# Gathering eight node tiles inside the attention, spreading the node steps anew, and starting gathers inside the borders of a two-layer graph network on one core

## The chip, the cores and the metric

The kernel runs on one core of one Trainium2 chip. The metric is the device time of one execution in microseconds (us). It is lower when better.

## The reference, cut to what matters

There are 10,000 nodes with 512 features and 2,500 edges. The first layer is an attention over the edges, the second two graph convolutions.

```python
origin, destination = (edge_index[0], edge_index[1])
x_norm = _layernorm(x, ln_g, ln_b)
q, k, v = (x_norm @ W + b for each)            # scores per edge and head, softmax by origin
values = jax.ops.segment_sum(att[:, :, None] * v[destination], origin, num_segments=N)
x1 = _layernorm(x + (x + (values @ W1 + b1) @ W2 + b2))
# twice, with W0_1, W1_1, b1 and then W0_2, W1_2, b2:
self_term = diag[:, None] * (x @ W0)
neigh = segment_sum(edge_vals[:, None] * (x @ W1)[edge_src], edge_dst)
h = relu(self_term + neigh + b)
out = _layernorm(x1 + (h2 + x1) * 0.5)
```

A node that is the origin of no edge gets no values: its `x1` is `layernorm(x + half_c)` with a constant row `half_c`. A node that is the destination of no edge gets no `neigh`. So most nodes are plain rows through dense products.

## The kernel before, in words

Each product of 512 by 512 weights is made of 12 matmuls (`product`, L190): both sides are split into a high and a low part, four chunks of 128 each, and `transpose_tile` (L181) turns a tile of rows in four transposes ahead of it. The node list `node_of` holds 7,500 plain nodes in 59 tiles of 128 (`MID`); the first 39 (`FREE`) touch no edge at all. The edges are 20 tiles of 125 (`ET`).

The program is a row of blocks with a barrier between them. The attention block (L1062 to L1506) goes through the 20 edge tiles, and its GpSimd queue does small work in certain tiles: field look-ups, row sends, and in tiles 8 to 11 `later_weights`, which loads a half of one weight matrix (512 KB) into `later_w`, casts it to the high part and subtracts for the low part. Tiles 8 and 9 do this for `dense2_w`, tiles 10 and 11 for `conv2_w`.

The last block holds five stages and a tail, and every engine goes through them in the same written order:

- `sums(sum1)`: for each of 20 edge tiles GpSimd gathers a tile of `z_rows` into one of six buffers `g`, TensorE adds it up by destination (L2300), ScalarE carries the last row into the next tile (L2052), VectorE adds the bias (L2164, tile `res`), and SyncE stores it.
- `bridge1`, `hidden` (per edge tile: a gather of `neigh1`, VectorE's add L2182, transposes, one product with `conv2_w`), `bridge2`, `sums(sum2)` (as `sum1`), `bridge3`.
- `rest`: 40 tiles of rows that touch edges, each with a gather of `neigh`, an add `r_h`, one product and a scattering send to `out` (L2015).

Between them go the node steps. Step k does, on each engine, one part of each of several node tiles: GpSimd gathers rows of x for tile k+7 (`fetch_x`, L1580) and their four fields (`fetch_fields`, L1564), adds `half_c` for tile k+4 (`add`, L1586), and sends finished tile k-3 (L1592). VectorE and ScalarE normalize tile k+3 (L1674, L1680, L1623, L1687, L1692, L1633), TensorE transposes tile k+2 and k-1 and multiplies tile k (`dense1`) and k-2 (`dense2`). Steps up to about k = 41 are full; from there on a step has one product only. A wait for the send of tile k-3 stands last in GpSimd's step, so its queue moves on only when ScalarE has finished that tile.

`STEPS` says which steps each stage has, and `share` spreads them over its 20 edge tiles. Before, `sum1` has steps -7 to 13, `bridge1` 14 and 15, `hidden` 16 to 26, `bridge2` 27 and 28, `sum2` 29 to 52, `bridge3` 53 to 59. At the border from `sum1` to `hidden`, GpSimd does both bridge steps, waits that all sums are stored, and then issues the first three gathers of `hidden`. At the border from `hidden` to `sum2` it does both bridge steps, waits for the stored rows, and then issues the first five gathers of `sum2`.

## Time and profile before

| what | value |
|---|---|
| three timed runs | 1204.1, 1208.08 (median), 1211.77 us |
| the profiled execution | 1205.97 us, its span 1204.2 us |
| mean granted TensorE clock (1 is 2.4 GHz) | 0.944 |
| TensorE matmul busy | 1044.3 us, 87% of the span |
| VectorE, ScalarE, GpSimd busy | 780.5, 547.1, 774.1 us |
| attention ends, last block begins | 543.7, 547.0 us |
| `sum1`, `hidden`, `sum2` (from the first `res` or transpose of each) | 555.1, 703.5, 871.6 us |
| ScalarE's first tile fill for `rest` | 1019.0 us |

Times in the profile count from the start of the span. A row of the timeline gives start, duration, engine, line of the kernel, operation, output and input, and in brackets how long the engine was idle before it and what ended that. A wait row gives the waiting instruction, what it waited for, the sum in us, how many times, and the longest.

### The profile page before, as it was taken

What the parts mean: (1) busy time and instruction counts of PE and PEld (TensorE: products, weight loads), DVE (VectorE), ACT (ScalarE), POOL (GpSimd) and SP (SyncE); (2) the same over time, 40 slices, a digit from 0 to 9 for tenths busy, and PEclk for the clock granted to TensorE, in tenths of its full rate; (3) what the DMA queues carried; (4) which work ended last, traced back from release to release, by engine and by line L of the source; (5) the groups of instructions that cost most, each with busy time, mean ns of one, the idle gap of its engine ahead of it and who ended that gap; (6) DMA issues with size and microseconds to landing.
All of it is one profiled execution on the core that took longest, in us unless ns stands there. A gap on an engine that the chain in (4) does not pass through costs nothing. (4 is left out here: it accounts for less than half of the span.)

```text
span 1204.2 us, 15603 instructions
## 1 busy us (share of the span) xinstructions
PE 1044.3 (87%) x4756; PEld 799.2 (66%) x4756; DVE 780.5 (65%) x1811; ACT 547.1 (45%) x914; POOL 774.1 (64%) x757
## 2 busy tenths in 40 slices
PE   4698988966599999995799979999799899999983
PEld 2486776745478878871577757777577667776762
DVE  7766666647766676632677845555477766688874
ACT  3455555623244444431444533443344445577652
POOL 6268888733777856746866656655665575488872
PEclk9799999978699999995899989999899999999997
DMA  8522222110343345316654322222343476666781
GB/s 257 180 68 66 78 78 77 45 34 33 77 65 104 81 132 158 94 53 201 189 166 150 114 74 91 82 86 83 113 131 127 161 243 232 219 179 221 242 271 68
DMA packets 91702, 154.28 MB, mean 128 GB/s; under 512 B 36562, under 2 KB 36812, under 8 KB 91370
## 3 DMA queue, kind: packets, MB, share of 16 engines
q0 software_dynamic: 37200, 79.00, 22.4%
q1 hardware_dynamic: 53056, 71.79, 18.0%
q10 hardware_dynamic: 1364, 2.50, 0.8%
q8 instruction: 39, 0.64, 0.2%
q14 instruction: 43, 0.35, 0.1%
HBM read 102.07 MB, written 67.95 MB: 141 GB/s over the span
## 5 line engine op out<-in xcount | busy, mean ns | idle before, releaser
L190 PE MATMUL n_mm<-w_slot_hi,n_hi 128*128 128x512 f32 (+2 forms) x276 | 115.0, 417 | 1.2 <-DVE n_lo L2202 1.1
L1592 POOL DMA_INDIRECT out<-n_s,node_of x39 | 39.9, 1024 | 108.3 <-ACT n_s L1661 65.6
L190 PE MATMUL n_mm<-w_slot_lo,n_hi 128*128 128x512 f32 (+2 forms) x276 | 109.2, 396 | 0.0
L190 PE MATMUL n_mm<-w_slot_hi,n_lo 128*128 128x512 f32 (+2 forms) x276 | 109.0, 395 | 0.0
L330 ACT ACTIVATE waste<-key_row,key_col 125x2500 bf16<-125x2500 f32 x40 | 94.7, 2367 | 5.7 <-PEq L160 5.7
L297 POOL DMA_INDIRECT order<-node_i,place_i x79 | 78.0, 988 | 24.1 <-issue 24.1
L190 PE MATMUL n_mm<-w_dense_hi,n_hi 128*128 128x512 f32 x196 | 90.1, 460 | 2.6 <-DVE n_h L1715 2.6
L190 PE MATMUL n_mm<-w_dense_lo,n_hi 128*128 128x512 f32 x196 | 78.4, 400 | 0.0
L190 PE MATMUL n_mm<-w_dense_hi,n_lo 128*128 128x512 f32 x196 | 78.1, 398 | 0.0
L1586 POOL TENSOR_TENSOR n_xs<-n_xs,half_c 128x512 f32<-128x512 f32 (+1 forms) x59 | 76.3, 1294 | 2.3 <-DMA n_xs<-in_x,node_of 1.0
L1580 POOL DMA_INDIRECT n_xs<-in_x,node_of x59 | 59.5, 1009 | 17.1 <-issue 16.8
L2164 DVE SCALAR_TENSOR_TENSOR res<-dst_sum,neigh_b 126x512 f32<-126x512 f32 x40 | 27.6, 691 | 63.1 <-issue 32.8
L266 POOL DMA_INDIRECT xg<-in_x,edge_i x40 | 44.9, 1121 | 35.9 <-issue 34.0
L1633 ACT ACTIVATE n_x<-n_xs,n_rs 128x512 f32<-128x512 f32 (+1 forms) x59 | 48.1, 816 | 32.5 <-DVE n_rs L1692 32.5
L1959 POOL DMA_INDIRECT g_pair<-z_rows,dplace x40 | 43.3, 1083 | 28.0 <-issue 27.7
L1623 ACT ACTIVATE n_rs<-n_mv,eps 128x1 f32<-128x1 f32 (+1 forms) x59 | 17.3, 293 | 96.4 <-DVE n_mv L1680 96.1
L1698 DVE TENSOR_TENSOR n_lo<-n_tp,n_hi 128x512 fp32r<-128x512 f32 (+1 forms) x59 | 40.6, 688 | 31.2 <-ACT n_hi L1641 30.2
L2300 PE MATMUL dst_sum<-g_pair,dst_match 126*126 126x512 f32 x80 | 50.2, 713 | 11.5 <-ACT g_pair L2049 7.1
L190 PEld LDWEIGHTS n_mm<-w_slot_hi,n_lo 128*128 128x128 f32 (+2 forms) x276 | 51.5, 186 | 13.0
L190 PEld LDWEIGHTS n_mm<-w_slot_hi,n_hi 128*128 128x128 f32 (+2 forms) x276 | 51.6, 187 | 11.6 <-DVE n_lo L2202 1.9
L190 PEld LDWEIGHTS n_mm<-w_slot_lo,n_hi 128*128 128x128 f32 (+2 forms) x276 | 51.8, 188 | 9.6
L190 PE MATMUL p_q<-w_query_hi,p_hi 128*125 128x512 f32 x80 | 34.6, 432 | 23.5 <-DVE p_lo L391 16.7
(399 smaller groups left out, 3346.1 us busy)
## 6 DMA issues: line engine op xcount, KB each, us to landing
neigh<-res SPq DMA_DIRECT2D x60, 256.0 KB, 2.9
x_src<-x SPq DMA_DIRECT2D x20, 256.0 KB, 2.2
z_rows<-z SPq DMA_DIRECT2D x20, 256.0 KB, 2.9
z_rows<-res SPq DMA_DIRECT2D x20, 256.0 KB, 2.4
n_xs<-x_src SPq DMA_DIRECT2D x20, 256.0 KB, 3.9
x_mid<-n_x SPq DMA_DIRECT2D x19, 256.0 KB, 2.4
m_mid<-n_h SPq DMA_DIRECT2D x19, 256.0 KB, 2.7
n_xs<-x_mid SPq DMA_DIRECT2D x19, 256.0 KB, 3.1
```

The source lines that it names most:

```text
L190: last = nc.tensor.matmul(bank[0:m, :], a[:, k, 0:m], b[:, k, :], start=(n == 0), stop=(n == 3 * KC - 1))
L266: pool.indirect_dma_start(xg[j][b4][:, :], None, x, bass.IndirectOffsetOnAxis(ap=edge_i[:, j, a.t:a.t + 1], axis=0), bounds_check=bound["N ...
L297: pool.indirect_dma_start(order, bass.IndirectOffsetOnAxis(ap=place_i[:, t:t + 1], axis=0), node_i[:, t:t + 1], None, bounds_check=bound[" ...
L330: nc.scalar.activation(waste[:, j, :], key_row[:, j, :], ACT.Sign, scale=-1.0, bias=key_col[:, j, bass.ds(a.t, 1)], accum_out=sums[:, j, b ...
L1580: self.pool.indirect_dma_start(xs[b][0:m, :], None, x, bass.IndirectOffsetOnAxis(ap=node_of[0:m, c:c + 1], axis=0), bounds_check=self.node ...
L1586: nc.gpsimd.tensor_tensor(xs[b][0:m, :], xs[b][0:m, :], half_c[0:m, :], ALU.add).then_inc(n_y, 1)
L1592: self.pool.indirect_dma_start(out, bass.IndirectOffsetOnAxis(ap=node_of[0:m, c:c + 1], axis=0), s2[c % NS][0:m, :], None, bounds_check=se ...
L1633: nc.scalar.activation(x1s[c % 8][0:m, :], xs[c % NX][0:m, :], ACT.Identity, scale=rs[0][b][0:m, 1:2], bias=rs[0][b][0:m, 2:3])\
L1698: nc.vector.tensor_tensor(lo1[b][:, :, 0:m], chunks(tp1[:, :], m), hi1[b][:, :, 0:m].bitcast(F32), ALU.subtract)\
L1959: pool.indirect_dma_start(g[b][0:TC, :], None, z_rows if s.first else z2_rows, bass.IndirectOffsetOnAxis(ap=dplace[:, 2, t:t + 1], axis=0) ...
L2164: nc.vector.scalar_tensor_tensor(res[b][0:TC, :], sum_ps[t % NSUM][0:TC, :], 1.0 if s.first else 1.0 / 3.0, neigh_b[0:TC, s.c0:s.c0 + D], ...
L2300: nc.tensor.matmul(sum_ps[b][0:TC, :], match[t], g[bg][0:TC, :], start=True, stop=True).then_inc(s.sum, 1)
```

## The change

1. The eight buffers `xs`, their semaphores and `later_w` are allocated ahead of the attention. In the attention's tiles 11 to 14 GpSimd gathers the rows of x of node tiles 0 to 7, two a tile (`early_x`), after a wait for the node list; in tile 15 it adds `half_c` to four of them (`early_add`).
2. `later_weights` for `conv2_w` leaves the attention's tiles 10 and 11. Its two slices are loaded by SyncE in `sum1`'s tiles 3 and 9, cast on ScalarE and subtracted on VectorE in tiles 6 and 12 (`W_AT`). TensorE waits for both ahead of `hidden`.
3. Three node steps, -3 to -1, stand ahead of `sums(sum1)` on every engine; GpSimd issues the first five gathers of `sum1` ahead of them. Steps are spread as 0 to 18 in `sum1`, 19 and 20 in `bridge1`, 21 to 30 in `hidden`, 31 and 32 in `bridge2`, 33 to 52 in `sum2`; `bridge3` is as before.
4. In both borders GpSimd issues the first gathers of the next stage (three of `hidden`, five of `sum2`) after the first bridge step, not after the second.
5. `fetch_fields` goes two tiles ahead and not seven. `fetch_x` and `add` leave out the tiles done in the attention.

```diff
+        NX, EARLY_X, EARLY_ADD = 8, 8, 4
+        xs = [whole.enter_context(nc.sbuf_tensor(f"n_xs{b}", [P, D], F32)) for b in range(NX)]
+                def early_x(c):
+                    alone(pool)
+                    pool.indirect_dma_start(xs[c][:, :], None, x, bass.IndirectOffsetOnAxis(ap=node_of[:, c:c + 1], axis=0),
+                                            bounds_check=bound["N"], oob_is_err=False).then_inc(n_x[c], 16)
+                def early_add(c):
+                    pool.wait_ge(n_x[c], 16)
+                    nc.gpsimd.tensor_tensor(xs[c][:, :], xs[c][:, :], half_c[:, :], ALU.add).then_inc(n_y, 1)
...
+                    if a.c == 11:
+                        pool.wait_ge(a_order, 32)
+                    if 11 <= a.c < 15:
+                        early_x(2 * (a.c - 11))
+                        early_x(2 * (a.c - 11) + 1)
+                    if a.c == 15:
+                        for c in range(EARLY_ADD):
+                            early_add(c)
...
                         copy_keys()
-                        later_weights(2, w12g, conv2_w, 0)
-                    if a.c == 11:
-                        later_weights(3, w12g, conv2_w, 2)
...
-        FIRST, END = -7, MID + 1
-        STEPS = dict(sum1=(FIRST, 14), bridge1=(14, 16), hidden=(16, 27), bridge2=(27, 29), sum2=(29, 53), bridge3=(53, END))
+        FIRST, END = -3, MID + 1
+        STEPS = dict(start=(FIRST, 0), sum1=(0, 19), bridge1=(19, 21), hidden=(21, 31), bridge2=(31, 33), sum2=(33, 53), bridge3=(53, END))
...
-                node(self.fetch_fields, k + 7, FREE)
-                node(self.fetch_x, k + 7)
-                node(self.add, k + 4)
+                node(self.fetch_fields, k + 2, FREE)
+                if k + 7 >= EARLY_X:
+                    node(self.fetch_x, k + 7)
+                if k + 4 >= EARLY_ADD:
+                    node(self.add, k + 4)
...
+                        if s.first and t in (W_AT[0] - 3, W_AT[1] - 3):
+                            i = W_AT.index(t + 3)
+                            if i:
+                                sp.wait_ge(w_lo, i)
+                            sp.dma_start(later_w[:, :, :], weight_rows(w12g)[:, 2 * i:2 * i + 2, :]).then_inc(w_in, 16)
...
+                for t in range(NG - 1):
+                    fetch_sum(sum1, t)
+                for k in range(*STEPS["start"]):
+                    nodes.step(k)
                 sums(sum1)
                 for k in range(*STEPS["bridge1"]):
                     nodes.step(k)
-                sum1.wait_stored(pool)
+                    if k == STEPS["bridge1"][0]:
+                        sum1.wait_stored(pool)
+                        for t in range(3):
+                            fetch_h(t)
                 hidden()
                 for k in range(*STEPS["bridge2"]):
                     nodes.step(k)
-                pool.wait_ge(h_pre, ET)
-                for b in range(2):
-                    pool.wait_ge(h_store[b], 16 * (ET // 2))
+                    if k == STEPS["bridge2"][0]:
+                        pool.wait_ge(h_pre, ET)
+                        for b in range(2):
+                            pool.wait_ge(h_store[b], 16 * (ET // 2))
+                        for t in range(NG - 1):
+                            fetch_sum(sum2, t)
...
+                    if s.first:
+                        for k in range(*STEPS["start"]):
+                            nodes_scalar(act, k)
...
+                        if s.first and t in W_AT:
+                            i = W_AT.index(t)
+                            act.wait_ge(w_in, 16 * i + 16)
+                            nc.scalar.activation(conv2_w[0][:, 2 * i:2 * i + 2, :], later_w[:, :, :], ACT.Copy).then_inc(w_hi, 1)
...
+                        if s.first and t in W_AT:
+                            i = W_AT.index(t)
+                            dve.wait_ge(w_hi, i + 1)
+                            nc.vector.tensor_tensor(conv2_w[1][:, 2 * i:2 * i + 2, :], later_w[:, :, :],
+                                                    conv2_w[0][:, 2 * i:2 * i + 2, :].bitcast(F32), ALU.subtract).then_inc(w_lo, 1)
```

## Rows read from the trace of the kernel before

**Rows 1.** Stretches: window, its us, busy us of PE, PEld, DVE, ACT, POOL, clock, DMA share, GB/s.

```profile
547.00:560.00 13.00, 8.24 (x13) 2.85 (x13) 5.59 (x12) 1.80 (x3) 9.56 (x9) 0.50 0.61 166
...
860.00:880.00 20.00, 12.92 (x47) 9.14 (x46) 7.03 (x19) 6.37 (x12) 12.25 (x12) 0.74 0.45 129
```

**Rows 2.** Waits of TensorE: us in total, times, longest.

```profile
PE dst_sum L2300 <- ACT g_pair L2049: 7.1, 1, 7.1
```

**Rows 3.** Timeline of VectorE and TensorE in `sum1`.

```profile
555.09 0.69 DVE L2164 SCALAR_TENSOR_TENSOR res<-dst_sum,neigh_b 126x512 f32<-126x512 f32 x1 [2.48 <-ACT g_pair L2052]
...
566.88 0.69 DVE L2164 SCALAR_TENSOR_TENSOR res<-dst_sum,neigh_b 126x512 f32<-126x512 f32 x1 [1.96 <-PE dst_sum L2300]
571.79 0.69 DVE L1674 BATCH_NORM_STATS2 n_st<-n_xs 128x6 f32<-128x512 f32 x1 [4.22 <-POOL n_xs L1586]
...
574.44 1.11 PE L181 MATMUL n_tp<-ident,n_x 128*128 128x128 f32 x4 [5.37 <-ACT n_x L1633]
...
602.85 0.69 DVE L2164 SCALAR_TENSOR_TENSOR res<-dst_sum,neigh_b 126x512 f32<-126x512 f32 x1 [1.19 <-ACT g_pair L2052]
...
610.72 0.69 DVE L2164 SCALAR_TENSOR_TENSOR res<-dst_sum,neigh_b 126x512 f32<-126x512 f32 x1 [1.10 <-issue]
```

**Rows 4.** Timeline of GpSimd early in `sum1`.

```profile
580.87 1.28 POOL L1586 TENSOR_TENSOR n_xs<-n_xs,half_c 128x512 f32<-128x512 f32 x1
```

**Rows 5.** Timeline of VectorE at the border from `sum1` to `hidden`.

```profile
672.12 0.68 DVE L2164 SCALAR_TENSOR_TENSOR res<-dst_sum,neigh_b 126x512 f32<-126x512 f32 x1
...
695.97 0.20 DVE L1759 TENSOR_SCALAR n_rs<-n_mv,n_rs 128x1 f32<-128x1 f32 x1
...
702.67 0.69 DVE L2182 TENSOR_TENSOR res<-m_all,g_pair 125x512 f32<-125x512 f32 x1 [6.50 <-DMA g_pair<-neigh,in_place]
```

**Rows 6.** Timeline of GpSimd at both borders.

```profile
692.09 1.03 POOL L1592 DMA_INDIRECT out<-n_s,node_of  x1 [1.16 <-ACT n_s L1661]
...
699.46 1.02 POOL L1978 DMA_INDIRECT g_pair<-neigh,in_place  x1 [0.31 <-issue]
...
856.48 1.02 POOL L1592 DMA_INDIRECT out<-n_s,node_of  x1 [1.82 <-ACT n_s L1661]
...
864.29 1.09 POOL L1959 DMA_INDIRECT g_pair<-z_rows,dplace  x1 [0.31 <-issue]
```

**Rows 7.** Timeline of TensorE in `hidden`: first matmuls of two neighbouring node steps.

```profile
747.06 0.48 PE L190 MATMUL n_mm<-w_dense_hi,n_hi 128*128 128x512 f32 x1
...
760.76 0.48 PE L190 MATMUL n_mm<-w_dense_hi,n_hi 128*128 128x512 f32 x1
```

**Rows 8.** Timeline of VectorE in `sum2`: tiles 0, 9, 10, 17, 18, 19.

```profile
871.57 0.69 DVE L2164 SCALAR_TENSOR_TENSOR res<-dst_sum,neigh_b 126x512 f32<-126x512 f32 x1 [10.29 <-ACT g_pair L2052]
...
949.28 0.69 DVE L2164 SCALAR_TENSOR_TENSOR res<-dst_sum,neigh_b 126x512 f32<-126x512 f32 x1 [1.42 <-issue]
...
965.21 0.69 DVE L2164 SCALAR_TENSOR_TENSOR res<-dst_sum,neigh_b 126x512 f32<-126x512 f32 x1 [2.01 <-ACT g_pair L2052]
...
1004.03 0.69 DVE L2164 SCALAR_TENSOR_TENSOR res<-dst_sum,neigh_b 126x512 f32<-126x512 f32 x1 [1.42 <-issue]
...
1008.68 0.69 DVE L2164 SCALAR_TENSOR_TENSOR res<-dst_sum,neigh_b 126x512 f32<-126x512 f32 x1 [1.42 <-issue]
...
1011.84 0.68 DVE L2164 SCALAR_TENSOR_TENSOR res<-dst_sum,neigh_b 126x512 f32<-126x512 f32 x1
```

**Rows 9.** Timeline of GpSimd and VectorE in the attention.

```profile
427.12 0.82 POOL L1215 DMA_DIRECT2D later_w<-in_L_gnn_W  x1
...
433.24 2.40 POOL L1219 TENSOR_TENSOR w_slot_lo<-later_w,w_slot_hi 128x1024 fp32r<-128x1024 f32 x1
434.07 1.66 DVE L1356 TENSOR_SCALAR match<-m_all,src_fields 125x125 fp32r<-125x125 f32 x1
...
455.71 0.28 DVE L1356 TENSOR_SCALAR match<-m_all,src_fields 125x125 fp32r<-125x125 f32 x1
...
503.22 1.01 POOL L1162 DMA_INDIRECT xrow<-in_x,node_src  x1 [0.31 <-issue]
```

More of the change, by code:

```diff
@@ L1031, in build @@
         TC = T + 1
-        conv2_w = [whole.enter_context(nc.sbuf_tensor(f"w_conv2_{p}", [P, KC, D], F32R)) for p in ("hi", "lo")]
+        NX, EARLY_X, EARLY_ADD = 8, 8, 4
+        xs = [whole.enter_context(nc.sbuf_tensor(f"n_xs{b}", [P, D], F32)) for b in range(NX)]
+        n_x = [nc.alloc_semaphore(f"n_x_buf{b}") for b in range(NX)]
+        n_y = nc.alloc_semaphore("n_y")
+        later_w = whole.enter_context(nc.sbuf_tensor("later_w", [P, 2, D], F32))
         dcol = whole.enter_context(nc.sbuf_tensor("dcol", [TC, ET, 4], F32))
@@ L1509, in build @@
         sb, ps = holder(whole)
-        NX, NS = 8, 3
-        xs = [sb(f"n_xs{b}", [P, D]) for b in range(NX)]
+        NS = 3
+        conv2_w = [sb(f"w_conv2_{p}", [P, KC, D], F32R) for p in ("hi", "lo")]
         x1s = [sb(f"n_x1_{b}", [P, D]) for b in range(8)]
@@ L1950, in _, with fetch_sum @@
                 nodes = NodePool(pool)
-                def sums(s):
-                    def fetch(t):
-                        b = t % NG
-                        if t >= NG:
-                            pool.wait_ge(s.sum, t - NG + 1)
-                            pool.wait_ge(s.g[b], 16 * (t // NG))
-                        alone(pool)
-                        pool.indirect_dma_start(g[b][0:TC, :], None, z_rows if s.first else z2_rows,
-                                                bass.IndirectOffsetOnAxis(ap=dplace[:, 2, t:t + 1], axis=0),
-                                                bounds_check=bound["E"], oob_is_err=False).then_inc(s.g[b], 16)
-                    for t in range(NG - 1):
-                        fetch(t)
+                def fetch_sum(s, t):
+                    b = t % NG
+                    if t >= NG:
+                        pool.wait_ge(s.sum, t - NG + 1)
+                        pool.wait_ge(s.g[b], 16 * (t // NG))
+                    alone(pool)
+                    pool.indirect_dma_start(g[b][0:TC, :], None, z_rows if s.first else z2_rows,
+                                            bass.IndirectOffsetOnAxis(ap=dplace[:, 2, t:t + 1], axis=0),
+                                            bounds_check=bound["E"], oob_is_err=False).then_inc(s.g[b], 16)
@@ L1965, in sums, with fetch_h @@
+                def sums(s):
                     for t in range(ET):
                         if t + NG - 1 < ET:
[L1967 removed]
+                            fetch_sum(s, t + NG - 1)
                         for k in share(*s.steps, t, ET):
                             nodes.step(k)
[L1971 to L1982 removed]
+                def fetch_h(t):
+                    b4 = t % 4
+                    if t >= 4:
+                        pool.wait_ge(h_nb[b4], 16 * (t // 4))
+                    pool.wait_ge(h_fill, t + 1)
+                    alone(pool)
+                    pool.indirect_dma_start(hnb[b4][:, :], None, neigh1, bass.IndirectOffsetOnAxis(ap=in_place[:, t:t + 1], axis=0),
+                                            bounds_check=bound["E"], oob_is_err=False).then_inc(h_nb[b4], 16)
@@ L2271, in _ @@
                     prepare(t)
+                for k in range(*STEPS["start"]):
+                    nodes_vector(dve, k)
                 sums(sum1)
@@ L2360, in _ @@
                     keys(t)
+                for k in range(*STEPS["start"]):
+                    nodes_tensor(pe, k)
                 sums(sum1)
```

23 lines of the change are left out of this document (7 added, 16 removed).

## The prediction, made before the change was run

> **What bounds the kernel now.** I read the busy table by stretches first: TensorE is full nearly everywhere from 400 to 1040 us, but in the first stretch of the last block it works 8.24 of 13 us with the clock at 0.50, and around the second border 12.92 of 20 us at a mean clock of 0.74 [rows 1]. So there are three holes: the start of `sum1` and two borders. The waits of TensorE name the last one: 7.1 us for ScalarE's first carry of `sum2` [rows 2], which itself waited for a gather. Then the timelines, engine by engine.
>
> Start of `sum1`: sum tiles 0 to 4 run alone, 2.95 us apart ((566.88 - 555.09)/4), and the first node tile is normalized at 571.79, because VectorE stood 4.22 us for GpSimd's add [rows 3]. GpSimd has a gather, a field gather, a row gather and an add (1.28 us) in each tile and never waits there [rows 4]; that comes to 5.2 us a tile. The first step with everything in it (k = 3) follows the `res` at 602.85, in tile 10; from there a tile with a full step takes 7.87 us [rows 3].
>
> What sets those 7.87 us is not TensorE (24 matmuls 0.233 us apart, four-part transposes and the sum are about 7.3) but a circle: VectorE waits 1.10 us ahead of each `res` [rows 3] for the carry, which ScalarE does only after the normalizations of the step. Without a sum tile a step is TensorE's, about 6.5 us. In `hidden` two tiles and one step take 13.70 us (760.76 - 747.06) [rows 7], and TensorE is nearly full there. In the tail `rest` the chain of waits runs along GpSimd's adds and sends. The change leaves it alone, so it should move as a block.
>
> **Milestones instead of a list of savings.** Every stage is bound differently, so I rebuild the time of each stage's end with the new spread. All times are of the profiled execution; its own time is 1205.97 us, 1.8 more than its span, and 2.1 under the median of the three timed runs.
>
> *Attention.* Two weight blocks go: each is 8.5 us of GpSimd's queue (427.12 to 435.64) [rows 9], and the two for `conv2_w` took 8.2 and 9.7, 17.9 together. Eight gathers of 1.01 + 0.3 us come (10.5) and four adds of 1.28 + 0.18 (5.8), in all 16.3. GpSimd's last row gather of the block starts at 503.22 [rows 9]; the value it waits for (`u` of tile 16) was ready at 501.3, so the queue can't come out earlier by more than 2 us, and 20 look-ups of 1.3 follow, ending at 530.6, 13 us ahead of the block's end. So the new work costs nothing. Without this cover (if the queue got all 16.3 us later) the barrier would come about 6 us late. The wait for the node list has behind it the row gathers of the attention; the list was asked for in tile 2, so the wait should be empty.
>
> Here a rule of the Trainium skill bears on the change (SBUF — State Buffer, the section "SBUF: two separate sides"). First the row: VectorE's `match` takes 0.28 us at 455.71 but 1.66 at 434.07, and it ends at 435.7 with GpSimd's subtraction (433.24 + 2.40) [rows 9]. The page says that the two engines share a pair of ports as an exclusive lock, and that whoever comes second stands still for the whole instruction, also a VectorE operation with two SBUF inputs against a GpSimd one that reads SBUF. By that rule the trace agrees, and the new subtractions on VectorE can each stand behind an add of 1.28 us; the sum by the page would be 2.6 us worse than with the rule left out.
>
> *Start.* The first three `match` tiles are ready at 551.6 in both kernels. Now three steps come first. The chain of one row of statistics to its transposed tile is 571.79 to 574.44, 2.65 us [rows 3]. The second and third add about 3.4 each: normalize 0.8, transpose 0.9 to 1.1 at the low clock, high part 0.6, low part 0.7, ending of the norm. That is 9.4, so 561.0. From the first carry (551.48) to the first `res` (555.09) took 3.6, so tile 0's `res` comes at 564.6. Tile 1 without a step: +2.95 = 567.5. k = 0 with its product at the low clock (12 matmuls in 5.3 us, as after the second border): +7.4 = 575.0. k = 1: +4.6. k = 2: +6.2 (before, 596.65 to 602.85). So k = 3 begins at **585.8** in tile 4, against 602.85 in tile 10. From there 14 intervals of 7.86 reach tile 18 at 695.8; the last `res` follows 6.4 later, at 702.2, as 665.75 to 672.12 before.
>
> *Weights in `sum1`.* The copy on ScalarE (1.1 us, twice the 0.6 of half that size) lies in its 2.75 us of idle time ahead of the statistics. The subtraction on VectorE (1.3 us, twice 0.68) lies in the 1.10 us ahead of `res`, where 0.4 of `match` is besides: 0.3 us each remain, with the bound at 0 below and 1.3 + 0.3 above. I take 0.6 for both: 702.8. If that cover were gone they would cost 2.6.
>
> *First border.* Before, four steps ran from the last `res` at 672.12 to 696.17 (24.05) [rows 5]. Now three: 17.95, so 720.8. Then VectorE waited 6.50 us for the gather [rows 5], which GpSimd issued at 699.46. With the gathers behind the first bridge step they are issued after the send of 692.09, at 693.4 [rows 6], 6.0 earlier, and land 0.5 us after the step's end. Gain 6.0. Of the step that is moved behind them (fields, row gather, add, send) the add comes 4.0 us later, at 701.0 in the old count, and it is wanted at 701.7: just free. `hidden` begins at 722.1 on TensorE.
>
> *`hidden`.* Ten steps on ten pairs of tiles: 137.0, plus 1.0 at the head: 138. Before, 11 steps took 145.0 (703.51 to 848.54). So 860.1. *Second border*: two steps, 13.1 as before: 873.2.
>
> *Second border's gathers.* Issued at 857.8, behind the send at 856.48, and not at 864.29 [rows 6], 6.5 us earlier. ScalarE's carry could then go at once at 862.2 (old count) and not at 867.94, and TensorE doesn't fall to the low clock: the first `res` comes 3.0 after TensorE's last matmul, before 9.93 (861.64 to 871.57) [rows 8], so 876.2. But here the moved step costs: five gathers of 1.39 stand ahead of GpSimd's add, which ends 6.9 later, and VectorE waits 2.65 for it. 878.9.
>
> *`sum2`.* Seven tiles of 7.87, one of 8.4 (k = 40), one of 7.8, ten with a half step of 4.65 (1008.68 - 1004.03), the last 1.5 shorter as its `res` waits for no carry (3.16) [rows 8]: 116.4. k = 40 is where step 39 and 40 shared a tile before and took 15.93 us (949.28 to 965.21) [rows 8] against 13.6 for such a pair elsewhere. So the last `res` is at 995.3, against 1011.84. Only one half step follows and not two: ScalarE begins the fills of `rest` at 999.3, against 1019.0. **The sum is 19.7 us.** It has no room for new waits, and such waits nearly always come (VectorE at a GpSimd add after a border, ports): bounds 0 and 8, since one of 6.9 is the largest delay that I moved. I take 1.8, as the two places with little slack are known and small. Forecast: 17.9 less, 1188.1 for a profiled execution, **1190.2** by the median.
>
> **Rivals.** *A, the borders give little.* GpSimd's send in the first bridge step waits for ScalarE, and the step pushed behind the gathers feeds tiles three steps on. If the displaced adds (4.0 and 6.9 us late) hold VectorE, the borders' 6.0 and 6.9 go: 19.7 - 12 leaves about 8, 1200. For: VectorE did wait for GpSimd's add at 571.79 [rows 3]. Against: GpSimd waits for ScalarE in every steady tile (1.16 and 1.82 us) [rows 6], so it has slack to catch up. *B, the start gives nothing.* If three steps in a row cost 5.2 each, as the steps did when GpSimd set the pace, k = 3 begins 6 us later, leaving 12 to 14: 1195. Against: the 5.2 are GpSimd's, whose work is gone there. *C, the other side: the clock.* TensorE's clock stood at 0.50 until products ran without holes [rows 1]. If the new sum tiles with steps leave holes enough that it stays at 1.2 GHz, each tile costs 24 x (0.47 - 0.233) = 5.7, less 0.5 of slack, 5.2 us. Four such tiles eat the gain, and from six on the kernel is over 1% slower: about 1222 at six. Against: tiles 10 to 19 had the same holes before, and their stretches show 1.00. *D, it doesn't do what it says*: the early rows aren't what held the start, as the carries did. Then the borders alone stay: 11 to 12 us less, 1196.
>
> **How the numbers follow.** Forecast (1183 to 1196) 0.68, A 0.14, B 0.08, D 0.04, C 0.04, other 0.02. 1% is 12 us, about what a measurement can tell here. Under 1196: the forecast and part of B and D, 0.75. Within 1%: A, the rest of B and D and part of the other, 0.20. Slower: C and a share of the other, 0.05. The lower end is the sum with nothing lost and runs that scatter by 4 us; the upper end takes in A with its bound of 8: 1183 to 1204.
>
> **What the profile will show.** First `stats` of a node tile near 551.7 and k = 3's `res` near 586 in tile 4; TensorE's hole of 7.55 at `hidden` under 2 us; 7.1 ahead of `sum2` under 2 us; VectorE waiting 1 to 3 us for GpSimd's add in `sum2`'s first tile; 7.87 a tile in `sum1` up to tile 18; the two subtractions on VectorE 1.3 us long; the attention's end at 543.7 within 1 us. The forecast is wrong if a tile of `sum1` takes over 8.2, if the attention ends later, or if `rest` grows: its first gathers wait for stores of `sum2` that now lie nearer.

## The result: 1.1% faster, with a loss in the attention that the forecast had at nothing

| | before | after |
|---|---|---|
| median | 1208.99 us of 4 runs (1204.1 to 1211.77) | 1194.28 us of 4 runs (1190.93 to 1195.54) |
| profiled execution, its span | 1205.97, 1204.2 us | 1195.54, 1193.8 us |
| mean granted TensorE clock | 0.944 | 0.948 |
| start of `u`, tile 0 of the attention | 329.17 | 330.92 |
| first `memset` of the last block | 547.14 | 555.65 |
| ScalarE's first fill for `rest` | 1018.97 | 1006.09 |
| the end, counted from that fill | 185.2 | 187.7 |

The ratio is 0.9888, with a 95% interval of 0.986 to 0.9916. The forecast was 1190.2 in a range of 1183 to 1204: direction and range hold. But the table shows that two things happened, of opposite sign. From the last block's memset to the first fill it now takes 450.44 us and not 471.83, 21.4 less. VectorE writes the tile `u` once for each edge tile, so it serves as a clock of the attention: from `u` of tile 0 to that memset it takes 224.73 and not 217.97: 6.8 more. The two ends (+1.75 ahead of `u`, +2.5 in `rest`) are scatter: over the thirteen kernels profiled here the first ran from 327.0 to 330.9 and the second from 185.0 to 187.7, with no order between them.

**The attention.** Timelines of VectorE, GpSimd, ScalarE and TensorE in the kernel after, tiles 14 and 15.

```profile
481.43 0.69 DVE L1422 SCALAR_TENSOR_TENSOR u<-a_attn_ps,xrow 125x512 f32<-125x512 f32 x1
...
489.73 5.21 DVE L1373 TENSOR_SCALAR match<-m_all,src_fields 125x125 fp32r<-125x125 f32 x1
489.84 5.01 POOL L1231 TENSOR_TENSOR n_xs<-n_xs,half_c 128x512 f32<-128x512 f32 x4
495.81 0.63 ACT L1295 ACTIVATE wv_hi<-wvs 125x512 fp32r<-125x512 f32 x1 [5.92 <-DVE wvs L1377]
...
496.86 0.68 DVE L1422 SCALAR_TENSOR_TENSOR u<-a_attn_ps,xrow 125x512 f32<-125x512 f32 x1
...
501.67 1.09 PE L181 MATMUL a_tp_x<-ident,x 125*128 125x125 f32 x4 [3.56 <-ACT x L1319]
...
508.87 0.59 PE L181 MATMUL a_tp_v<-ident,vals 125*128 125x125 f32 x4
...
514.92 0.59 PE L181 MATMUL a_tp_x<-ident,x 125*128 125x125 f32 x4
...
519.53 0.59 PE L181 MATMUL a_tp_v<-ident,vals 125*128 125x125 f32 x4
```

`u` comes every 10.66 us in the tiles before; here it takes 15.43. A `match` (VectorE's comparison that says which edges of the tile belong together) is 0.28 us long elsewhere [rows 9] and 5.21 here, and it ends 0.1 us behind GpSimd's four additions, which run without a pause from 489.84 to 494.85. ScalarE and then TensorE wait in their turn. The stretches (columns as in [rows 1]) show the second half of the loss: behind that hole TensorE's clock is at the lower of its two levels, and `u` of tile 16 comes 12.21 us after that of tile 15.

```profile
490.00:495.00 5.00, 5.00 (x25) 4.01 (x24) 5.00 (x2) 0.00 (x0) 4.84 (x4) 1.00 0.30 93
...
500.00:505.00 5.00, 3.33 (x12) 3.04 (x13) 2.31 (x7) 2.53 (x5) 2.46 (x3) 0.53 0.31 107
505.00:510.00 5.00, 5.00 (x20) 3.90 (x20) 2.68 (x8) 1.61 (x3) 0.00 (x0) 0.78 0.14 52
```

By `u`, tile 15 is 4.8 us late and tile 16 another 1.6; the last 0.4 of the 6.8 is spread over other tiles. TensorE's rows split the same loss by cause. It stood for 3.56 us, and then the work from the transposes of `x` to those of `vals` took 7.20 us (501.67 to 508.87), where the next tile takes 4.61 (514.92 to 519.53): 2.6 us by the slower clock, 6.2 in all.

**The last block.** Timeline of VectorE in the kernel after: start, k = 3, the first weight slice, the first border, the second border, the last `res`.

```profile
555.65 2.11 DVE L2312 MEMSET res<- 32x512 f32 x4 [10.02 <-PEq L160]
...
560.07 0.68 DVE L1693 BATCH_NORM_STATS2 n_st<-n_xs 128x6 f32<-128x512 f32 x1
...
593.99 0.69 DVE L2203 SCALAR_TENSOR_TENSOR res<-dst_sum,neigh_b 126x512 f32<-126x512 f32 x1 [1.19 <-ACT g_pair L2084]
...
616.07 1.34 DVE L2215 TENSOR_TENSOR w_conv_lo<-later_w,w_conv_hi 128x1024 fp32r<-128x1024 f32 x1
710.56 0.68 DVE L2203 SCALAR_TENSOR_TENSOR res<-dst_sum,neigh_b 126x512 f32<-126x512 f32 x1
...
728.85 0.69 DVE L2226 TENSOR_TENSOR res<-m_all,g_pair 125x512 f32<-125x512 f32 x1
...
731.56 2.30 DVE L2226 TENSOR_TENSOR res<-m_all,g_pair 125x512 f32<-125x512 f32 x1
...
883.41 0.69 DVE L2203 SCALAR_TENSOR_TENSOR res<-dst_sum,neigh_b 126x512 f32<-126x512 f32 x1 [3.42 <-ACT g_pair L2084]
...
887.32 0.70 DVE L1693 BATCH_NORM_STATS2 n_st<-n_xs 128x6 f32<-128x512 f32 x1 [2.55 <-POOL n_xs L1603]
...
893.93 0.69 DVE L2203 SCALAR_TENSOR_TENSOR res<-dst_sum,neigh_b 126x512 f32<-126x512 f32 x1 [1.43 <-ACT g_pair L2084]
...
1002.11 0.68 DVE L2203 SCALAR_TENSOR_TENSOR res<-dst_sum,neigh_b 126x512 f32<-126x512 f32 x1
```

These answer [rows 3], [rows 5] and [rows 8]. The first `stats` of a node tile come 4.4 us after the memset and wait for nobody; k = 3 follows a `res` 38.3 us after it (before: 55.7). At the first border VectorE no longer waits for a gather, and TensorE's hole there is 1.75 us and not 7.55. At the second the first `res` comes 327.8 us after the memset (before: 324.4, with four steps fewer done), and the wait that took the place of the old one is the forecast's own: 2.55 us for GpSimd's addition. GpSimd at both borders and TensorE's waits show why:

```profile
724.42 1.02 POOL L1609 DMA_INDIRECT out<-n_s,node_of  x1 [0.77 <-ACT n_s L1680]
725.74 1.02 POOL L2001 DMA_INDIRECT g_pair<-neigh,in_place  x1 [0.31 <-issue]
...
732.00 1.30 POOL L1603 TENSOR_TENSOR n_xs<-n_xs,half_c 128x512 f32<-128x512 f32 x1
...
876.72 1.10 POOL L1984 DMA_INDIRECT g_pair<-z_rows,dplace  x1 [0.31 <-issue]
...
886.00 1.29 POOL L1603 TENSOR_TENSOR n_xs<-n_xs,half_c 128x512 f32<-128x512 f32 x1
```

```profile
PE dst_sum L2346 <- ACT g_pair L2081: 4.1, 2, 3.0
```

The gathers stand directly behind the first send of each border, and the addition of the step that was pushed back stands behind all of them. TensorE's 7.1 us ahead of `sum2` [rows 2] are gone (1.15 remain there), and its clock stays up:

```profile
868.00:888.00 20.00, 18.85 (x93) 14.94 (x92) 10.98 (x28) 7.49 (x15) 14.63 (x14) 1.00 0.47 143
```

Before, the stretch around that border had 0.74 [rows 1].

### The profile page after: what moved, and what is told of

It is laid out like the page before. It is cut to its first block and busy times, and to the rows that moved or that the text cites. A ratio compares the mean times of both kernels' runs of the same rounds, so it can differ in the third digit from the quotient of the medians.

```text
span 1193.8 us, 15605 instructions
## 1 busy us (share of the span) xinstructions
PE 1042.4 (87%) x4756; PEld 799.3 (67%) x4756; DVE 788.6 (66%) x1813; ACT 547.7 (46%) x916; POOL 765.4 (64%) x751
## 5 line engine op out<-in xcount | busy, mean ns | idle before, releaser
L190 PE MATMUL n_mm<-w_dense_hi,n_hi 128*128 128x512 f32 x196 | 87.7, 447 | 3.6 <-DVE n_h L1734 3.6
L1603 POOL TENSOR_TENSOR n_xs<-n_xs,half_c 128x512 f32<-128x512 f32 (+1 forms) x55 | 71.3, 1297 | 2.6 <-DMA n_xs<-in_x,node_of 1.4
L1597 POOL DMA_INDIRECT n_xs<-in_x,node_of x51 | 51.4, 1007 | 15.0 <-issue 14.7
L190 PEld LDWEIGHTS n_mm<-w_dense_hi,n_hi 128*128 128x128 f32 x196 | 37.8, 193 | 27.5 <-issue 20.2
L1441 DVE TENSOR_TENSOR a_lo_x<-a_tp_x,a_hi_x 128x500 fp32r<-128x500 f32 x20 | 13.6, 680 | 62.4 <-ACT a_hi_x L1326 62.4
```

The source lines that it names most:

```text
L190: last = nc.tensor.matmul(bank[0:m, :], a[:, k, 0:m], b[:, k, :], start=(n == 0), stop=(n == 3 * KC - 1))
L1597: self.pool.indirect_dma_start(xs[b][0:m, :], None, x, bass.IndirectOffsetOnAxis(ap=node_of[0:m, c:c + 1], axis=0), bounds_check=self.node ...
L1603: nc.gpsimd.tensor_tensor(xs[b][0:m, :], xs[b][0:m, :], half_c[0:m, :], ALU.add).then_inc(n_y, 1)
```

## The experiments

Runs of a kernel scatter by some us, in e2 from 1203.35 to 1213.37 about a median of 1206.25, so each is also read in four pieces of its profiled execution. "Attention" is from `u` of tile 0 to the last block's first memset, "block" from there to the first fill for `rest`; times in us, medians with the number of runs, ratios against the kernel before on the same chip with their 95% interval.

```
kernel                        u(0)   attention  block   rest   median (runs)   ratio
before                        329.2  217.97     471.83  185.2  1208.99 (4)
after                         330.9  224.73     450.44  187.7  1194.28 (4)     0.9888 (0.986 to 0.9916)
e1_adds_between_sends         327.3  222.13     450.26  186.3  1188.39 (4)     0.985 (0.9809 to 0.9891)
e2_four_adds_in_before        328.7  218.64     473.39  187.0  1206.25 (10)    1.0007 (0.9981 to 1.0033)
e3_borders_as_before          329.7  224.74     462.55  187.2  1204.72 (10)    0.9987 (0.9971 to 1.0003)
e4_gathers_in_last_block      330.2  217.78     457.38  186.8  1192.72 (4)     0.9883 (0.9842 to 0.9924)
e5_four_adds_two_sends_on     328.2  223.90     472.43  185.9  1212.15 (1)
e6_adds_in_a_gap              327.9  218.32     450.34  186.9  1186.11 (4)     0.9842 (0.9815 to 0.987)
e7_adds_behind_the_looks      328.1  218.13     450.43  186.0  1185.0 (4)      0.9834 (0.9814 to 0.9855)
e8_two_gathers_ahead          329.7  218.47     448.83  187.0  1185.06 (4)     0.9825 (0.9802 to 0.9848)
e9_three_gathers_ahead        327.0  218.05     447.78  185.0  1181.47 (4)     0.9796 (0.9763 to 0.9828)
e10_two_steps_at_the_start    330.2  218.06     444.07  185.6  1179.8 (1)
e11_no_steps_at_the_start     329.2  218.44     443.73  187.1  1180.92 (4)     0.9789 (0.9757 to 0.9821)
```

The kernels before on those chips had medians of 1205.56 (e1 to e4), 1204.7 (e5 to e8) and 1206.89 (e9 to e11). Kernels with the same code in a piece show its scatter: the attention of e7 to e11 took 218.05 to 218.47 us, the block of the kernel after, e1, e6 and e7 450.26 to 450.44, and that of the kernel before, e2 and e5 471.83 to 473.39. Differences of 0.4 us in the attention are not told apart.

### What costs 6.8 us in the attention

**e1_adds_between_sends**

```diff
-                    if a.c == 15:
-                        for c in range(EARLY_ADD):
-                            early_add(c)
...
                             send_slot(t)
+                            if a.c == 15 and t - 15 < EARLY_ADD:
+                                early_add(t - 15)
```

> The kernel after, with the same four additions of half_c by GpSimd in the attention's tile 15, but one behind each of the four sends that follow, and not four in a row ahead of the first. Theory P (ports): four additions back to back (5.01 us) keep VectorE standing for as long as they last, as a match of 125x125 took 5.21 us there and 0.28 elsewhere; apart, each costs VectorE at most its own 1.28 us and mostly nothing. Then the gap from u of tile 14 to u of tile 15 falls from 15.4 to 11 to 12 us, no match takes over 1.6 us, the last block begins 5 to 7 us earlier (549 to 551 in place of 555.5), and the time is about 1188. Rival Q (queue): what hurts is the 5.8 us of work ahead of the sends and of the next row gather in GpSimd's queue. All of it is still there, so the last block begins within 2 us of 555.5 and the time stays at 1193 to 1195.

The gap fell to 12.1 us and the block began at 549.45, but `u` of tile 0 was 3.6 us earlier here than in the kernel after. From there on, 2.6 of the 6.8 us are back, and 4.2 stay lost. Apart, the additions hit other operations, one after the other (VectorE and GpSimd, in tile 15):

```profile
487.50 1.90 DVE L1398 TENSOR_SCALAR a_rec<-a_rec,end_f 125x8 f32<-125x8 f32 x1
488.06 1.30 POOL L1231 TENSOR_TENSOR n_xs<-n_xs,half_c 128x512 f32<-128x512 f32 x1
...
490.62 1.84 DVE L1423 TENSOR_TENSOR y<-u,half_c 125x512 f32<-125x512 f32 x1
```

The first is 0.23 us long elsewhere, the second 0.69. TensorE then had a hole of 2.01 us, the stretch from 495 to 500 shows a clock of 0.67, and `u` of tile 16 came 12.96 us after that of tile 15. So the queue (Q) can't be the whole cost, since all of its work is still there, and splitting isn't the whole cure either.

**e2_four_adds_in_before**

```diff
                     if a.c == 15:
+                        for i in range(4):
+                            pool.wait_ge(a_w_lo, 4 if i < 2 else 3 + i)
+                            nc.gpsimd.tensor_tensor(later_w[:, i % 2, :], later_w[:, i % 2, :], half_c[:, :], ALU.add).then_inc(a_w_lo, 1)
```

> The kernel before, and nothing of the change but four more additions of 128x512 by GpSimd in a row, ahead of the sends in the attention's tile 15. They add half_c to the two halves of the buffer from which the parts of the weights are made, after its last use; the output is not touched. Theory P (ports): they alone make the loss. A small operation of VectorE takes about 5 us there, u of tile 15 comes about 15 us behind u of tile 14 and not 10.6, the last block begins 6 to 7 us later than in the kernel before (553 to 554 in place of 547.0), and the time rises by 6 to 7 us, to 1215. Rival R (traffic): the loss comes from the eight early gathers of x, or from their landing; then the four additions cost under 1.5 us and the time stays at 1209.

Theory P as I had put it missed: the same four additions, in a row and at the same place of the queue, cost 0.7 us of attention, little more than its scatter, and nothing that the medians show. The rows say why, and give P a place. VectorE (its idle time in brackets) and GpSimd:

```profile
494.74 5.03 POOL L1247 TENSOR_TENSOR later_w<-later_w,half_c 128x512 f32<-128x512 f32 x4
...
496.78 0.68 DVE L1428 TENSOR_TENSOR a_lo_x<-a_tp_x,a_hi_x 128x500 fp32r<-128x500 f32 x1 [3.18 <-ACT a_hi_x L1313]
497.38 0.68 DVE L1393 TENSOR_TENSOR vals<-a_sum,a_rec 125x512 f32<-125x512 f32 x1
497.98 1.88 DVE L1360 TENSOR_SCALAR match<-m_all,src_fields 125x125 fp32r<-125x125 f32 x1
```

In the kernel before GpSimd's queue is later, as the weight blocks stood in it: the row of additions starts 166.0 us after `u` of tile 0, and 158.9 in the kernel after, so that it meets VectorE's work for tile 16 and not for 15. It began while VectorE was idle; the next two operations read PSUM (`a_tp_x`, `a_sum`) and kept their 0.68 us in the middle of the row of additions; only the `match`, all in SBUF, waited for its end, and that was near.

**e5_four_adds_two_sends_on**: the same lines behind `send_slot(16)`, the second send of tile 15.

> The kernel before with the same four additions in a row as in e2_four_adds_in_before, two sends (2.6 us) further on in GpSimd's queue. In e2 they ran from 494.74 to 499.77, mostly beside VectorE's idle time and two operations that read PSUM, and the match that stood in their way (497.98) lost only 1.6 us. Theory P, now with a place: an operation of VectorE with all its operands in SBUF can't start while the additions run, one that reads PSUM can. Two sends on the additions begin near 497.4, just ahead of the match, which then takes 4 to 4.5 us, the gap from u of tile 14 to u of tile 15 is 14.5 to 15.5 us in place of 10.6, and the last block begins 4 to 6 us later after u of tile 0 than in e2 (223 to 225 us in place of 218.6). Rival R (it needs the kernel after: the early gathers, or a queue that is ahead): as e2, the match under 2 us and 218 to 219.5.

```profile
496.51 5.04 POOL L1254 TENSOR_TENSOR later_w<-later_w,half_c 128x512 f32<-128x512 f32 x4
...
497.24 4.41 DVE L1360 TENSOR_SCALAR match<-m_all,src_fields 125x125 fp32r<-125x125 f32 x1
```

`u` of tile 16 comes 14.6 us after that of tile 15, that of tile 17 another 12.6 later (the tiles lie one further than I had named, as in e2), and the attention takes 223.90: 5.3 more than in e2, by a move of two sends. This is nearly the whole loss of the kernel after, in a kernel that has nothing else of the change. It ran once; the medians play no part in this reading. R falls.

**e6_adds_in_a_gap**

```diff
-                    if a.c == 15:
-                        for c in range(EARLY_ADD):
-                            early_add(c)
...
                             send_slot(t)
+                            if t == 12:
+                                for c in range(EARLY_ADD):
+                                    early_add(c)
```

> The kernel after with its four additions in a row, unsplit, but in tile 14 behind the third of its five sends, so that they run from about 485.9 to 491, beside VectorE's idle time of 3.2 us and the two operations behind it, which read PSUM. Theory P with a place: only the match at 489.7 meets their tail and loses 1.2 to 1.5 us; the last block begins 218.5 to 220.5 us after u of tile 0 (224.7 in the kernel after, 218.0 in the kernel before), and the time is 1188 to 1190. Rival S (it is the row of four without a pause that costs, wherever it stands): 223 to 225, and 1193 to 1194.

```profile
482.97 5.02 POOL L1231 TENSOR_TENSOR n_xs<-n_xs,half_c 128x512 f32<-128x512 f32 x4
...
486.32 1.76 DVE L1373 TENSOR_SCALAR match<-m_all,src_fields 125x125 fp32r<-125x125 f32 x1
```

A row of four without a pause costs 0.35 us of attention, which is within its scatter, when it starts 3.3 us ahead of the `match` and not with it. `u` of tile 15 was 1.3 us late and that of tile 16 came 9.65 after it, so most of a delay of that size is made up; TensorE had no hole there and its clock stayed up. S falls. So does what was left of Q: the four additions stand in one piece ahead of even more sends than in the kernel after.

**e7_adds_behind_the_looks**

```diff
                 pool.wait_ge(a_look, 16 * ET)
+                pool.wait_ge(a_x1, ET)
+                for c in range(EARLY_ADD):
+                    early_add(c)
```

(and the three lines in tile 15 out)

> The kernel after with the four additions at the very end of the attention's queue of GpSimd, behind the 20 look-ups and a wait for x of the last tile. There VectorE has one operation left, which reads PSUM, and TensorE 24 matmuls. Theory P: the attention loses nothing (last block 217.8 to 218.3 us after u of tile 0, as with no additions in e4_gathers_in_last_block, which also says that the eight early gathers cost nothing), and the head of the last block keeps what the early rows give (res of k = 3 at 38.0 to 38.5 us after the block's first memset). Time 1186 to 1188, against 1194 for the kernel after. Rival G (the early gathers have a part in the loss): 220 us or more, 1189 to 1192.

```profile
533.08 5.00 POOL L1231 TENSOR_TENSOR n_xs<-n_xs,half_c 128x512 f32<-128x512 f32 x4 [4.69 <-issue]
...
535.55 0.68 DVE L1441 TENSOR_TENSOR a_lo_x<-a_tp_x,a_hi_x 128x500 fp32r<-128x500 f32 x1 [3.46 <-ACT a_hi_x L1326]
```

218.13 us of attention, 0.2 from the kernel before, with all eight early gathers in it. The one operation of VectorE that falls into the additions reads PSUM and keeps its 0.68 us. The head of the block loses nothing (450.43). 1185.0 against 1194.28 is 9 us by medians from different chips; the two ratios to the kernel before, 0.9834 and 0.9888, differ by 6.5 us, and the attention alone by 6.6. Rival G falls.

**e4_gathers_in_last_block**

```diff
-                    if 11 <= a.c < 15:
-                        early_x(2 * (a.c - 11))
-                        early_x(2 * (a.c - 11) + 1)
-                    if a.c == 15:
-                        for c in range(EARLY_ADD):
-                            early_add(c)
...
-                for t in range(NG - 1):
+                for c in range(4):
+                    early_x(c)
+                for t in range(3):
+                    fetch_sum(sum1, t)
+                for c in range(EARLY_ADD):
+                    nodes.add(c)
+                for t in range(3, NG - 1):
                     fetch_sum(sum1, t)
+                for c in range(4, 8):
+                    early_x(c)
```

> The kernel after, with the eight gathers of x and the four additions taken out of the attention and put at the head of the last block's queue of GpSimd: four gathers of x, three gathers of sum1, the four additions, then the rest. Theory P says that the attention's end is then back where the kernel before had it (last block begins near 548, within 2 us), since nothing else in the change touches the attention. The head of the last block pays for it: the first gather of sum1 stands behind four others (5.2 us) and the additions wait for rows that land some 2 us after their issue, so the res of k = 3 comes 41 to 44 us after the block's start and not 38.5. Net 2 to 5 us less than the kernel after, 1190 to 1192. Rival: the early rows are worth more than that, because the first gathers of sum1 and the additions then hold up all three steps of the start one after another: 46 us or more after the block's start, so 1195 or more. A second rival: the attention's loss isn't from these instructions, and the block still begins near 555; then the time is 1198 or more.

The attention is whole again (217.78). The block pays 6.9 us for it, more than I had put: VectorE stands at the head for rows and additions (its idle time is in the row), and the `res` ahead of k = 3 comes 45.1 us after the memset.

```profile
559.07 0.69 DVE L1687 BATCH_NORM_STATS2 n_st<-n_xs 128x6 f32<-128x512 f32 x1 [6.56 <-POOL n_xs L1597]
```

So moving the gathers and additions forward is worth 6.9 us at the head of the block and cost 6.8 in the attention: as the change placed them, the two cancelled.

### What the borders and the start give

**e3_borders_as_before**: `k == STEPS["bridge1"][0]` and `k == STEPS["bridge2"][0]` become `[1] - 1`, the last step of each bridge.

> The kernel after, with the first gathers of hidden and of sum2 issued behind both steps of their bridge, as in the kernel before, and not behind the first of them. Everything else stays. Theory (the prediction's): hidden begins 6.0 us later, as VectorE waits about 6 us for the gather; at sum2 the gather comes 6.5 to 6.9 us later, TensorE stands about 7 us for the first carry, but VectorE's wait of 2.55 us for GpSimd's addition goes, so 4.3 us net. In all 10.3 us longer, about 1204.5. Rival A (the borders give little, the gain there is from fewer steps alone): under 3 us longer, 1194 to 1197.

```profile
733.78 0.69 DVE L2226 TENSOR_TENSOR res<-m_all,g_pair 125x512 f32<-125x512 f32 x1 [6.17 <-DMA g_pair<-neigh,in_place]
...
896.28 0.69 DVE L2203 SCALAR_TENSOR_TENSOR res<-dst_sum,neigh_b 126x512 f32<-126x512 f32 x1 [10.33 <-ACT g_pair L2084]
...
904.98 0.69 DVE L2203 SCALAR_TENSOR_TENSOR res<-dst_sum,neigh_b 126x512 f32<-126x512 f32 x1 [2.02 <-ACT g_pair L2084]
```

The 6.17 us at the first border and the 10.33 ahead of the first `res` of `sum2` are back, as in [rows 5] and [rows 8]. From the memset, `hidden` begins 179.35 and not 173.20 us on (6.15, expected 6.0), and the block is 12.1 longer (expected 10.3): the second border gives 6, not 4.3. Rival A falls. It also prices the rest: without the borders' gathers the block is 471.83 - 462.55 = 9.3 us shorter than before, by the early start and the spread of the steps.

**e8_two_gathers_ahead**

```diff
-                        for t in range(NG - 1):
+                        for t in range(2):
                             fetch_sum(sum2, t)
+                for t in range(2, NG - 1):
+                    fetch_sum(sum2, t)
                 sums(sum2)
```

(on top of e7_adds_behind_the_looks)

> As e7_adds_behind_the_looks, and in the second border two of the five first gathers of sum2 stand ahead of the second bridge step, three behind it. The prediction's account of that border says that the step's addition ends 4.15 us earlier, VectorE's wait of 2.55 us for it in the first tile goes (10.5 from the first to the second res become 7.9), and the first res comes no later. So 2.6 us less than e7: 1183.5 to 1185.5. Rival: the later gathers hold up the second or third tile, or the next addition is late in its turn, and the 2.6 us come back within three tiles: as e7.

```profile
883.82 0.69 DVE L2205 SCALAR_TENSOR_TENSOR res<-dst_sum,neigh_b 126x512 f32<-126x512 f32 x1 [1.43 <-ACT g_pair L2086]
...
886.37 0.69 DVE L1693 BATCH_NORM_STATS2 n_st<-n_xs 128x6 f32<-128x512 f32 x1 [1.19 <-POOL n_xs L1603]
```

Half of it: the wait in the first tile went, and the three gathers behind the step made the next addition late in its turn (1.19 us). The block is 1.6 shorter, which the medians (1185.0 and 1185.06) don't show.

**e9_three_gathers_ahead**

```diff
+                    ahead = NG - 1 if s.first else 3
                     for t in range(ET):
-                        if t + NG - 1 < ET:
-                            fetch_sum(s, t + NG - 1)
+                        if t + ahead < ET:
+                            fetch_sum(s, t + ahead)
...
-                        for t in range(NG - 1):
+                        for t in range(3):
                             fetch_sum(sum2, t)
```

(on top of e7_adds_behind_the_looks)

> As e7_adds_behind_the_looks, and all of sum2 looks three gathers ahead in place of five: three stand ahead of the second bridge step, and each tile issues one, so none is caught up on later. In e8_two_gathers_ahead the wait of 2.55 us in sum2's first tile went, but the three gathers put behind the step delayed the next addition, for which VectorE then waited 1.19 us: of 2.65 us, 1.35 stayed. Theory (queue order): with no pile of gathers behind the step either, both waits go, the intervals of the first two res of sum2 are 7.9 and 7.9 (e7: 10.53 and 7.87; e8: 7.88 and 9.17), and from the last block's first memset to the first fill of rest it takes 447.8 us (e7: 450.4, e8: 448.8). Time 1182 to 1183.5. Rival: three gathers ahead don't cover a gather's way, TensorE waits for them in every tile of sum2, and it is slower than e7 by 2 us or more.

```profile
872.92 0.69 DVE L2204 SCALAR_TENSOR_TENSOR res<-dst_sum,neigh_b 126x512 f32<-126x512 f32 x1 [3.42 <-ACT g_pair L2085]
...
880.79 0.69 DVE L2204 SCALAR_TENSOR_TENSOR res<-dst_sum,neigh_b 126x512 f32<-126x512 f32 x1 [1.43 <-ACT g_pair L2085]
...
888.67 0.69 DVE L2204 SCALAR_TENSOR_TENSOR res<-dst_sum,neigh_b 126x512 f32<-126x512 f32 x1 [1.43 <-ACT g_pair L2085]
```

7.87 and 7.88, and 447.78 for the block. Nothing waits for a gather in `sum2`; a prefetch of five was deeper than the way of a gather asked for, and its depth cost 2.65 us at the border. 1181.47 us, 2.0% under the kernel before on that chip (1.7 to 2.4).

**e10_two_steps_at_the_start** and **e11_no_steps_at_the_start** (on top of e9)

```diff
-        STEPS = dict(start=(FIRST, 0), sum1=(0, 19), ...
+        STEPS = dict(start=(FIRST, -1), sum1=(-1, 19), ...          e10
+        STEPS = dict(start=(FIRST, FIRST), sum1=(FIRST, 19), ...    e11
```

> As e9_three_gathers_ahead, and the third step of the start (k = -1) goes back beside sum1's tile 0, which has none. Theory (a step is cheaper beside a sum tile than ahead of all): the first res comes 3.2 us earlier, tile 0 gets 1.5 to 3 us longer, and the fifth res comes 0.3 to 2 us earlier than in e9. Rival (the steps of the start are cheap since nothing else runs there): the same time within 0.3 us, or later.

> As e9_three_gathers_ahead, but no step stands ahead of sum1: its 22 steps are spread over the 20 tiles, tiles 9 and 19 taking two. The rows are still gathered and added early. It asks what gave the start its gain, the early rows or the steps ahead of the sums. Theory E (the early rows): three steps alone cost 9.5 us ahead of the first res (17.5 us after the memset, against 8.0 in the kernel before); beside tiles 0 to 2 they cost a few tenths each, and the two tiles with two steps cost some 6.2 to 7.5 each more, where e9 has two tiles with one full step of 7.87 more. From the memset to the last res of sum1 that gives 1 to 5 us less than in e9, and a time of 1178 to 1182. Theory S (steps ahead of the sums are what helps, since a tile with two steps disturbs the circle as k = 39 and 40 did before, by 2.3 us each): the same or up to 3 us more than e9.

The first and the fifth `res` of e9, the fifth of e10, and of e11 the first `res` and the tile that takes two steps:

```profile
562.55 0.69 DVE L2204 SCALAR_TENSOR_TENSOR res<-dst_sum,neigh_b 126x512 f32<-126x512 f32 x1 [4.03 <-ACT g_pair L2085]
...
583.29 0.69 DVE L2204 SCALAR_TENSOR_TENSOR res<-dst_sum,neigh_b 126x512 f32<-126x512 f32 x1 [1.19 <-ACT g_pair L2085]
```

```profile
582.51 0.69 DVE L2204 SCALAR_TENSOR_TENSOR res<-dst_sum,neigh_b 126x512 f32<-126x512 f32 x1 [1.19 <-ACT g_pair L2085]
```

```profile
555.72 0.69 DVE L2204 SCALAR_TENSOR_TENSOR res<-dst_sum,neigh_b 126x512 f32<-126x512 f32 x1 [2.56 <-ACT g_pair L2085]
...
607.92 0.69 DVE L2204 SCALAR_TENSOR_TENSOR res<-dst_sum,neigh_b 126x512 f32<-126x512 f32 x1 [1.10 <-issue]
...
621.54 0.69 DVE L2204 SCALAR_TENSOR_TENSOR res<-dst_sum,neigh_b 126x512 f32<-126x512 f32 x1 [1.10 <-issue]
```

From the memset (545.06 in e9, 547.69 in e11) the first ones are 17.5 and 8.0 us away; in e10 it is 14.0 (562.32 - 548.31). In e10 the fifth `res` comes 34.2 us after the memset (548.31) and in e9 38.2: 4.0 us earlier, twice what I had put. The first `res` gave 3.5 of them; tile 0 grew by 1.8 and tile 1 shrank by 2.3, so beside tile 0 the third step costs nothing on balance. In e11 a tile with a second full step takes 13.62 us, 5.8 more than one with one, and the second doubled tile's extra step falls into the border. So of the 11.6 us that e11 is ahead of e9 at the last `res` of `sum1`, 6.1 go back at the border. Both blocks are 3.7 to 4.05 shorter than e9's; by medians e11 and e9 can't be told apart, and e10 ran once. So the early rows are what the start needs, and steps set ahead of all sums are the dearer way to use them. Theory E holds for the sign; its 1 to 5 us up to the last `res` were put at the wrong place (11.6 there, 5.5 of them left at `hidden`'s first addition, 4.05 at the end). Most of the last 1.4 go in `hidden`, at whose start TensorE's clock was 0.73 in e11 (715 to 720) and 1.00 in e9 (720 to 725).

## Why the prediction was right in sum, and which step failed

- **The attention: the step that failed.** It said "So the new work costs nothing." The queue of GpSimd was weighed in full (17.9 us out, 16.3 in, a value ready 2 us ahead), and that part holds: e6 has the same work in the queue, the additions even earlier, and e7 has it with the additions last, and both end within 0.4 us of before. What failed is the price of nothing for the new work: it left out what GpSimd's additions do to VectorE while they run. Four of them stood where a `match` starts, and that took 6.8 us: a hole of 3.56 us in TensorE, 2.6 by its slower clock behind the hole, and the rest spread over the tiles. The stated cost "if this cover is gone", about 6, is near the number by accident, for another reason. "The attention's end at 543.7 within 1 us" missed by 8.5, of which 1.75 came before anything that was changed. The prediction had named a later end of the attention as a sign that it is wrong, and that sign came.
- **The port rule.** The trace had shown it [rows 9], and I weighed it only for the new subtractions on VectorE. There it cost nothing: they took 1.34 and 1.35 us, and the two intervals 7.95 and 7.95 against 7.86, 0.1 each where I had 0.3 (2.6 by the rule). The Trainium skill (SBUF — State Buffer, "SBUF: two separate sides") says of a VectorE operation that needs the pair of ports it shares with GpSimd, and comes second, that it stands for the whole of GpSimd's instruction. The trace agrees and goes further: the `match` stood for up to four instructions (5.21, 4.41 in e5). The rule's place was the additions, not the subtractions.
- **The start** was sized right: first `res` 9.46 us later than with no step ahead (e9 against e11; forecast 9.4), k = 3's `res` 38.5 us after the block's first matmul (forecast 585.8 - 547.0 = 38.8), the last of `sum1` 155.0 (155.8). Rival B falls. Rival D too: the borders alone leave 9.3 us unexplained, and e4 gives the early rows 6.9. What I didn't see is that three steps ahead of the sums were 4 us dearer than needed (e10).
- **The first border**: 6.0 forecast, 6.15 by e3. The addition pushed back (732.00 to 733.30) was free as forecast: the statistics that need it start at 735.03 without a wait. But it fell beside `hidden`'s third addition, which took 2.30 us and not 0.69, the same lock once more.
- **`hidden`**: 137.6 on TensorE (729.69 to 867.25) for 138.
- **The second border**: wait of 2.65 forecast, 2.55 measured; the gathers gave 7.9 ahead of the first `res` (e3) where I had 6.9.
- **`sum2`**: last `res` 446.6 us after the block's first matmul, 448.3 forecast; the tile of k = 40 took 8.05 and not 8.4.
- **The sum**: the last block gave 21.4 against 19.7; the reserve of 1.8 for new waits in it wasn't needed, and 6.8 went where I had no term. 21.4 - 6.8 = 14.6 us; the medians differ by 14.7, the two profiled executions by 10.4. The forecast said 17.9. That it is only 3.3 off is luck: the 3.5 us that the block gave beyond it covered half of a loss of which it knew nothing. Rival C never showed in `sum1`: from 580 to 700 the clock is 1.00 and full tiles have their 7.86 us. That `rest` took 187.7 us and not 185.2 was another sign named; in the twelve other kernels it took 185.0 to 187.2, so no growth can be read from it.

## What to carry to other kernels

A GpSimd operation on SBUF is not free because its queue has room: look at what VectorE does in the very microseconds in which it runs, and put it beside idle time or operations that read PSUM; a row of them counts as one. When gathers are issued ahead of a step at a border, issue only as many as the steady loop needs in flight, or they make that step's own addition late. And where a gain is worked out from a queue's timeline, the same timeline says where the work was that it displaced: price that place too.

## What the runs showed of the hardware that I had not expected

- Behind four additions of GpSimd without a pause (5.0 us in all) an operation of VectorE from SBUF to SBUF waited until the last had ended, not the first: 5.21, 5.71 (e3), 4.41 and 1.88 us for one of 0.28, always ending 0.1 us behind the row's end. In e3 its record starts at 488.20, 0.6 ahead of that of the additions, and it still waited. So did the one at 487.50 in e1 (the addition at 488.06, behind a send) and `hidden`'s third addition at 731.56 (732.00, behind a gather). Whether GpSimd's additions begin earlier than the record says, or what GpSimd issues ahead of them holds VectorE too, is open; beside the gather issued at 729.68 an addition from SBUF to SBUF kept its 0.69 us (730.03).
- Operations that read PSUM ran at their own length in the middle of such a row (0.68 at 496.78, 497.38 and 535.55). Very small ones did too, even from SBUF, as this one inside an addition of the kernel after (GpSimd, then VectorE):

```profile
872.09 1.31 POOL L1603 TENSOR_TENSOR n_xs<-n_xs,half_c 128x512 f32<-128x512 f32 x1
```

```profile
872.54 0.20 DVE L1711 TENSOR_SCALAR n_rs<-n_mv,n_rs 128x1 f32<-128x1 f32 x1
```

One of 125x8 took 1.90 us beside an addition in e1. What parts the two wasn't tried.
- From 400 to 485 TensorE had been busy for 84.57 us at a granted clock of 1.00, and it stayed busy up to one hole of 3.56 us that ended at 501.67. The stretch 500 to 505 shows 0.53 and the next 0.78, the lower level (1.2 GHz) for most of that time. In e6 the same tile had no hole, kept 1.00, and made up 1.0 of the 1.3 us that it was late.
- Shorter holes lowered it too, and not always: behind one of 2.01 us in e1 495 to 500 shows 0.67. At one place of `sum2` TensorE stood for 2.69 us in both e8 (up to 930.93) and e9 (up to 926.61); the stretch of 5 us in which that ends shows 1.00 in e8 and 0.66 in e9. The length of a hole alone doesn't say what it costs.
